# LSTM weights split in smaller turns on GpSimd, two LSTM gates issued earlier, and two pieces of normalisation work moved

**Trace summary.** How to read it: one execution, slowest core, us unless ns; L and a number is a source line. 1 busy time by engine, 2 the same in 40 slices (tenths; PEclk the granted TensorE clock), 3 DMA queues, 4 the chain that set the end, 5 groups by cost and what they waited for, 6 DMA issues and landing times.

```text
span 461.8 us, 8052 instructions
## 1 busy us (share of the span) xinstructions
PE 437.6 (95%) x2568; PEld 383.4 (83%) x2568; DVE 379.1 (82%) x973; ACT 324.5 (70%) x635; POOL 76.8 (17%) x182
## 2 busy tenths in 40 slices
PE   6579999979998999999989999999999999999995
PEld 5358888879997999999968888899999988887874
DVE  3799999986778887788776888888888788888895
ACT  3479999966787678788666687667667675565452
POOL 5758840330319200000000000000000000000000
PEclk9689999989999999999999999999999999999998
DMA  8900000000000000000000000000000000002116
GB/s 244 334 40 1 2 2 1 0 1 0 1 1 2 0 0 0 0 0 1 0 0 2 0 2 0 0 1 2 0 1 0 2 1 1 0 23 70 45 48 182
DMA packets 14075, 11.68 MB, mean 25 GB/s; under 512 B 982, under 2 KB 12252, under 8 KB 13788
## 3 DMA queue, kind: packets, MB, share of 16 engines
q1 hardware_dynamic: 11404, 9.97, 7.1%
q10 hardware_dynamic: 2640, 1.33, 1.1%
HBM read 7.10 MB, written 4.19 MB: 24 GB/s over the span
## 4 chain that ended last, share of the span: by engine, by line
PE 71%; DVE 17%; ACT 3%; DMA 3%; issue 3%; DVEq 1%; SPq 1%; ACTq 0%
PE ps L985 47%; PE ps L1107 12%; PE ps L1111 6%; DVE score L716 4%; DVE score L682 4%; DMA xs<-in_x 3%; DVE xs L730 2%; PE ps L965 2%; DVE stats L672 2%; ACT work L609 1%; ACT v_norm L504 1%; PE ps L948 1%; PE ps L1055 1%; PE ps L1029 1%; PE ps L1025 1%
## 5 line engine op out<-in xcount | busy, mean ns | idle before, releaser
L609 ACT ACTIVATE work<-ps,bl 128x512 f32<-128x512 f32 (+2 forms) x204 | 111.0, 628 | 30.8 <-PE ps L1111 23.4
L985 PE MATMUL ps<-h_hi,wl_hi 128*128 128x512 f32 (+3 forms) x252 | 94.7, 376 | 4.0 <-DVE h_lo L776 3.2
L985 PE MATMUL ps<-h_hi,wl_lo 128*128 128x512 f32 (+3 forms) x252 | 94.0, 373 | 0.0
L985 PE MATMUL ps<-h_lo,wl_hi 128*128 128x512 f32 (+3 forms) x252 | 94.0, 373 | 0.0
L599 ACT ACTIVATE work<-work 128x512 f32<-128x512 f32 (+2 forms) x56 | 31.5, 570 | 44.5 <-DVE work L860 33.7
L985 PEld LDWEIGHTS ps<-h_hi,wl_hi 128*128 128x128 f32 x252 | 47.6, 189 | 11.6 <-issue 3.1
L985 PEld LDWEIGHTS ps<-h_lo,wl_hi 128*128 128x128 f32 x252 | 47.8, 190 | 7.6
L504 ACT ACTIVATE v_norm<-xs,shift,scale 128x128 f32 (+1 forms) x128 | 52.6, 487 | 1.5 <-POOL shift L406 1.5
L985 PEld LDWEIGHTS ps<-h_hi,wl_lo 128*128 128x128 f32 x252 | 47.7, 189 | 6.5
L1107 PE MATMUL ps<-s_hi,wl_hi 128*128 128x512 f32 (+2 forms) x144 | 51.9, 362 | 0.0
L1107 PE MATMUL ps<-s_hi,wl_lo 128*128 128x512 f32 (+2 forms) x144 | 51.4, 359 | 0.0
(11 more groups left out here) (136 smaller groups left out, 975.3 us busy)
## 6 DMA issues: line engine op xcount, KB each, us to landing
result<-xs SPq DMA_DIRECT2D x12, 256.0 KB, 2.3
work<-in_w_ih_t SPq DMA_DIRECT2D x1, 1024.0 KB, 9.8
work<-in_w_hh_t SPq DMA_DIRECT2D x1, 1024.0 KB, 8.7
xs<-in_x SPq DMA_DIRECT2D x2, 256.0 KB, 3.6
xs<-in_x SPq DMA_DIRECT2D x1, 512.0 KB, 7.8
result<-xs SPq DMA_DIRECT2D x4, 128.0 KB, 2.4
result<-xs ACTq DMA_DIRECT2D x4, 128.0 KB, 2.8
adj_raw<-in_adj ACTq DMA_DIRECT2D x1, 256.0 KB, 6.7
```

Source lines behind the costliest of these rows:

```text
L609: nc.scalar.activation(lw[:, par, g, 0:cols], ps[:, 4 * par + g, 0:cols], ACT.Tanh if g == G else ACT.Sigmoid, bias=bl[:, (p - 1) * GATES ...
L985: ins = nc.tensor.matmul(dst, a, b, start=start and n_ == 0, stop=stop and n_ == 2)
```

**Old kernel.**

| | before |
|---|---|
| median of 3 runs (lowest to highest) | 462.01 us (460.8 to 462.74) |
| profiled execution, its own time | 463.6 us |
| profiled execution, span | 461.8 us |
| TensorE busy | 437.6 us (95%) |
| VectorE busy | 379.1 us (82%) |
| ScalarE busy | 324.5 us (70%) |
| GpSimd busy | 76.8 us (17%) |
| mean granted TensorE clock | 0.979 |
| chain that ended last | PE 71%, DVE 17%, ACT 3%, DMA 3%, issue 3% |

**Task.**

```python
def _lstm_last(Wih, Whh, bih, bhh, xs):            # xs [N, p, H]
    def step(carry, x_t):
        h, c = carry
        g = x_t @ Wih.T + h @ Whh.T + bih + bhh
        i, f, gg, o = jnp.split(g, 4, axis=-1)
        c = sigmoid(f) * c + sigmoid(i) * tanh(gg)
        h = sigmoid(o) * tanh(c)
        return ((h, c), None)
    ...
# layer 0
h = relu(layernorm(x))
Wh = h @ W
e = leaky_relu(Wh @ a1 [:, None] + Wh @ a2 [None, :], 0.2)
x = x + softmax(where(adj == 0, -inf, e)) @ Wh
# layer 1
h = relu(layernorm(x))
h = relu(adj @ (h @ Wg0 + bg0))
h = relu(adj @ (h @ Wg1 + bg1))
for p in range(1, 5):
    wins = h[:, :nw * p].reshape(B * nw, p, H)
    h[:, arange(nw) * p + (p - 1)] = _lstm_last(Wih[p-1], Whh[p-1], bih[p-1], bhh[p-1], wins)
x = x + h
```

**Change tried.** GpSimd splits the weights of the two- to four-step LSTMs in twelve half-matrix turns; each turn waits for a pair of the one-step LSTM (pairs 1, 1, 2, 3, 4, 4, 5, 6, 7, 7, 8, 9), where before only the first turn waited. TensorE issues the input products of gates I and G of round 0, half 0, ahead of the one-step product of the last pair instead of behind it. In phase A, VectorE takes eight of the first layer norm's statistics at the end of tick 1 instead of the end of tick 0, that is behind the scores of the first pair. ScalarE does the second layer norm of the first pair between two operations of phase A's tick 16 instead of behind that tick.

```diff
-            def split_weights(p, m):
+            def split_weights(p, m, c):
                 i, j = (p - 1) // 2, (p - 1) % 2
-                for c in range(2):
-                    g = slice(c * 2 * D, (c + 1) * 2 * D)
-                    done(nc.gpsimd.tensor_copy(wl_of[0][i][:, j, m, g], wraw[:, m, p - 1, g]))
-                    ins = nc.gpsimd.tensor_tensor(wl_of[1][i][:, j, m, g], wraw[:, m, p - 1, g],
-                                                  wl_of[0][i][:, j, m, g].bitcast(fp32), ALU.subtract)
-                ins.then_inc(wl_ok, 1)
+                g = slice(c * 2 * D, (c + 1) * 2 * D)
+                done(nc.gpsimd.tensor_copy(wl_of[0][i][:, j, m, g], wraw[:, m, p - 1, g]))
+                done(nc.gpsimd.tensor_tensor(wl_of[1][i][:, j, m, g], wraw[:, m, p - 1, g],
+                                             wl_of[0][i][:, j, m, g].bitcast(fp32), ALU.subtract))
...
-            pool.wait_ge(one_lo, 1)
-            for n_, (p, m) in enumerate((p, m) for p in range(2, SKIPS + 1) for m in range(2)):
-                split_weights(p, m)
-                pool.wait_ge(wl_ok, n_ + 2)
+            for n_, (p, m, c) in enumerate((p, m, c) for p in range(2, SKIPS + 1) for m in range(2) for c in range(2)):
+                pool.wait_ge(one_lo, 1 + 3 * n_ // 4)
+                split_weights(p, m, c)
+            nc.gpsimd.nop().then_inc(wl_ok, 1)
...
+            def second_norm(t):                                  # ScalarE
+                act.wait_ge(ln_ok, t + (PAIRS + 1))
+                normalise(1, t, range(4), b_v)
+
             def phase_a(t, ph, live):
                 behind = (t - 1, ph - 1, lambda s: live(s + 1))
                 early_a(*behind)
                 first_norm(t, ph, live)
+                if isinstance(t, int) and t == PAIRS:
+                    act.wait_ge(a_T, PAIRS)
+                    second_norm(0)
                 late_a(*behind)
...
-                if live(0):
-                    after(act, b_lo[0], t, 0)
-                    if isinstance(t, int) and t == 0:
-                        act.wait_ge(a_T, PAIRS)
-                    act.wait_ge(ln_ok, t + (PAIRS + 1))
-                    normalise(1, t, range(4), b_v)
+                if live(0) and not (isinstance(t, int) and t == 0):
+
+                    act.wait_ge(b_lo[0], t)
+                    second_norm(t)
...
-                if isinstance(t, int) and t < 4:                 # VectorE, end of phase_a
-                    first_statistics(FIRST + 1 + t // 2, t % 2)
+                if isinstance(t, int) and 1 <= t < 4:
+
+                    for part in ((0, 1), (0,), (1,))[t - 1]:
+                        first_statistics(FIRST + 1 + t // 2, part)
...
+            def gate_of_window(r, k, par, g, stop):              # TensorE
+
+                v = (window_cols(h_hi, r, par, k), window_cols(h_lo, r, par, k))
+                return product(like_window(ps[:, 4 * par + g, :], r, par), weights(steps_of(r), 0, g), v, True, stop)
+
             def phase_b(t, ph, live):
                 if live(5):
...
+                    if isinstance(t, int) and t == PAIRS + 4:
+
+                        pe.wait_ge(wl_ok, 2)
+                        for s in range(1, 4):
+                            pe.wait_ge(b_lo[s], PAIRS)
+                        pe.wait_ge(one_lo, 4)
+                        for g in (I, G):
+                            gate_of_window(0, 0, 0, g, True).then_inc(c_gate[0], 1)
                     pe.wait_ge(b_lo[4], t - 4)
...
                         for g in gates:
+                            if (r, k, par) == (0, 0, 0) and g in (I, G):
+                                continue
...
-                            ins = product(like_window(ps[:, 4 * par + g, :], r, par), weights(p, 0, g), v, True, k == 0)
+                            ins = gate_of_window(r, k, par, g, k == 0)
```

More of the change, by code:

```diff
@@ L458, in _ @@
             nc.gpsimd.nop().then_inc(adjP_ok, 1)
-            def split_weights(p, m):
+            def split_weights(p, m, c):
                 i, j = (p - 1) // 2, (p - 1) % 2
-                for c in range(2):
-                    g = slice(c * 2 * D, (c + 1) * 2 * D)
-                    done(nc.gpsimd.tensor_copy(wl_of[0][i][:, j, m, g], wraw[:, m, p - 1, g]))
-                    ins = nc.gpsimd.tensor_tensor(wl_of[1][i][:, j, m, g], wraw[:, m, p - 1, g],
-                                                  wl_of[0][i][:, j, m, g].bitcast(fp32), ALU.subtract)
-                ins.then_inc(wl_ok, 1)
+                g = slice(c * 2 * D, (c + 1) * 2 * D)
+                done(nc.gpsimd.tensor_copy(wl_of[0][i][:, j, m, g], wraw[:, m, p - 1, g]))
+                done(nc.gpsimd.tensor_tensor(wl_of[1][i][:, j, m, g], wraw[:, m, p - 1, g],
+                                             wl_of[0][i][:, j, m, g].bitcast(fp32), ALU.subtract))
             pool.wait_ge(lstm_w_in, 32)
-            split_weights(1, 0)
-            pool.wait_ge(wl_ok, 1)
+            split_weights(1, 0, 0)
+            split_weights(1, 0, 1)
+            nc.gpsimd.nop().then_inc(wl_ok, 1)
             for c in range(4):
@@ L582, in phase_b @@
                     nc.scalar.activation(dst, ps[:, s - 1, :], ACT.Copy if s in (1, 3) else ACT.Relu).then_inc(b_hi[s], 1)
-                if live(0):
-                    after(act, b_lo[0], t, 0)
-                    if isinstance(t, int) and t == 0:
-                        act.wait_ge(a_T, PAIRS)
-                    act.wait_ge(ln_ok, t + (PAIRS + 1))
-                    normalise(1, t, range(4), b_v)
+                if live(0) and not (isinstance(t, int) and t == 0):
+                    act.wait_ge(b_lo[0], t)
+                    second_norm(t)
             ticks(act, 5, 4, phase_a, beside=phase_b, lag=1)
             ticks(act, 6, 1, phase_b, first=BESIDE)
-            act.wait_ge(wl_ok, 2 * SKIPS - 1)
+            act.wait_ge(wl_ok, 2)
             def cell_tanh(r, k, par):
@@ L989, in parts, with weights @@
                 return s_hi[:, s, :], s_lo[:, s, :]
+            def weights(p, m, g):
+                c = slice(g * D, (g + 1) * D)
+                return wl(0, p, m)[:, c], wl(1, p, m)[:, c]
+            def gate_of_window(r, k, par, g, stop):
+                v = (window_cols(h_hi, r, par, k), window_cols(h_lo, r, par, k))
+                return product(like_window(ps[:, 4 * par + g, :], r, par), weights(steps_of(r), 0, g), v, True, stop)
             def phase_b(t, ph, live):
@@ L1045, in _ @@
             ticks(pe, 6, 1, phase_b, first=BESIDE)
-            def weights(p, m, g):
-                c = slice(g * D, (g + 1) * D)
-                return wl(0, p, m)[:, c], wl(1, p, m)[:, c]
             def transpose_pair(q):
@@ L1061, in _ @@
                 if r == 0:
-                    pe.wait_ge(wl_ok, 2 * SKIPS - 1)
+                    pe.wait_ge(wl_ok, 2)
                     for s in range(1, 5):
@@ L1081, in _ @@
                         a_n = acts_before(r, k) - 1
-                        v = (window_cols(h_hi, r, par, k), window_cols(h_lo, r, par, k))
                         for g in gates:
+                            if (r, k, par) == (0, 0, 0) and g in (I, G):
+                                continue
                             if g in seen and (r, k) != (0, 0):
```

**Outcome.** New time over old: 0.9893, so faster.

| | before | after |
|---|---|---|
| median of 4 runs (lowest to highest) | 462.17 us (460.8 to 462.74) | 456.9 us (454.64 to 459.05) |
| ratio of the times, 95% interval | | 0.9893 [0.9871, 0.9916] |
| profiled execution, its own time | 463.6 us | 457.53 us |
| profiled execution, span | 461.8 us | 455.7 us |
| TensorE busy | 437.6 us (95%) | 438.3 us (96%) |

The ratio is 4.9 us of 462.17 (3.9 to 6.0 by the interval). The two profiled spans differ by 6.1 us, and TensorE's work did not change: it is as busy as before, VectorE 5 us less. The profiled execution of the kernel before (463.6 us) is slower than its slowest timed run, so the profiles show more than the times give.

What follows compares the result with a forecast made beforehand. TensorE sets the end from phase B on, losing time only to late low parts from VectorE; VectorE's scores pace the start. 462.0 - 3.5 - 1.1 - 1.0 = 456.4 us; predicted 456.5, between 454.9 and 459.2.

Steps and rivals of the forecast that it cites:

- Splitting the weights: Phase B, two ticks beside GpSimd's weight splits: of 3.58 us lost, nearly all comes back with spread turns, 3.5 us.
- Two gates early: End of phase B: six products fill TensorE's 1.41 us idle before the last pair's product; 1.1 us gained.
- Statistics behind the scores: Kernel start: statistics moved behind the first scores return ahead of the next pair's; half of 2.1 us counted, 1.0 us.
- The early second norm: First pair's second layer norm, earlier on ScalarE: fills its idle time but delays an eviction next to it; 0 us.
- The way to the other side: Phase B: turns meet SBUF operations; nine ticks lose 0.9 us each, 8.1 replacing 3.6; time 464.4 us; slower had chance 0.03.

**Why the prediction was right.**

Forecast were 456.5 us and a gain from three terms; measured are 456.9 us, 1.07% less than before [0.84 to 1.29%]. The main cause is the spread of GpSimd's weight splits: that edit alone took 457.99 us (ratio 0.9921), and taking it out of the changed kernel brought 3.0 us back (ratio 0.9957 against 0.9893).

**Splitting the weights: 3.5 us forecast, 3.59 in the profiles, 3.0 to 3.6 in the times. Right in cause and size.** In the kernel before, twelve half-matrices were split without a pause and met VectorE's operations whose two inputs lie in SBUF: three multiplies took 1.78 us instead of 0.82, the low part of the convolution came late, and TensorE waited. That it is the meeting and not the lack of pauses was shown by turns that were spread over nine ticks too but placed beside those operations: the multiplies took 1.58 to 1.81 us again and 2.9 us of the ticks were lost. Operations that read PSUM kept their 0.67 to 0.69 us beside GpSimd's turns. The Trainium skill's page "SBUF — State Buffer", section "SBUF: two separate sides", says that GpSimd and VectorE exclude each other, for a whole instruction, when VectorE runs an operation in a 2-port mode, or one with two SBUF inputs against a GpSimd operation that reads SBUF. The trace agrees, with 1.78 against 0.82 us for three multiplies with two SBUF inputs and 0.68 us unchanged for subtractions with one input in PSUM; at the start of the kernel a small VectorE operation with two SBUF inputs, 0.16 to 0.25 us long where the two did not meet, ended 0.03 us behind a GpSimd operation of 1.26 us.

The prediction counted the 3.58 us as one loss to late low parts. The trace says that nearly half of it is the clock: TensorE waits 1.80 us, and soon behind the wait its matmuls run at half the clock, 0.63 us apiece in place of 0.40. TensorE's timeline of the kernel before:

```profile
147.58 0.49 PE L985 MATMUL ps<-h_hi,wl_hi 128*128 x1 [1.80 <-DVE h_lo L776]
...
148.73 0.63 PE L985 MATMUL ps<-h_hi,wl_lo 128*128 x1
```

The granted clock of two stretches of 5 us of the kernel before, in the third column from the end:

```profile
145.00:150.00 5.00, 3.20 (x14) 2.49 (x13) 4.96 (x8) 4.44 (x11) 4.62 (x8) 0.85 0.00 2
150.00:155.00 5.00, 5.00 (x31) 4.63 (x30) 4.85 (x8) 2.22 (x4) 2.92 (x5) 0.81 0.00 0
```

With the pause-less turns put back into the changed kernel, TensorE waited twice (1.42 and 0.73 us), kept its full clock, 2.4 GHz, and lost 2.66 us. The granted clock there behind the wait of 1.42 us, in the same columns:

```profile
145.00:150.00 5.00, 5.00 (x35) 4.56 (x34) 4.82 (x8) 2.71 (x6) 4.42 (x9) 1.00 0.00 0
```

From the end of the late wait to the next tick it is 5.56 us in the kernel before (147.58 to 153.14) and 4.03 us behind the wait of 0.73 us at full clock, so the clock is 1.5 us of the 3.59. The same cause costs 2.7 or 3.6 us, by whether the clock falls to its lower level, 1.2 GHz, behind the wait; the two profiles of pause-less turns without a fall show 2.66, the one with it 3.59.

**Two gates early: 1.1 us forecast, 1.06 measured in the profiles. Right.** The wait of 1.41 us ahead of the last pair's product is filled by six matmuls, and a wait of 0.24 us for the last pair's activations is new. With the two gates put back, the wait of 1.41 us came back and the stretch took 1.06 us more. The times could not resolve it.

**Statistics behind the scores: 1.0 us forecast. This term was too large.** The prediction counted that the statistics come back ahead of the next pair's scores and that half of the 2.1 us is kept. At the first pair's scores the gain is real (2.2 us), but at the next pair's it is 0.15 to 0.69 us: sixteen statistics stand between the two in place of eight, and, which the prediction left out, VectorE now comes to its next small operations while GpSimd still splits the adjacency (`adjT_lo`, 1.26 us). In all five profiles with the statistics moved one of its two small operations there took 0.90 to 1.24 us, in the three others neither took more than 0.25. Beyond the scores the term cannot be found. The attention's last-but-two products come 85.20 to 87.54 us behind the landing of the input with the statistics moved, 86.43 to 86.99 with them in the old place; the 1.42 us that the profiles of before and after show at that point are 0.60 us of earlier landing (13.71 to 13.11) and 0.82 us inside that scatter. With the statistics alone put back the kernel took 456.57 us, no longer than the changed one, but the intervals leave 1.6 us either way. What the move is worth at the end of the kernel stays open.

**The early second norm: 0 forecast, 0.4 us where the clock stays up.** The reason given was that the norm fills idle time of ScalarE but delays an eviction. In the profiles of before and after the passage from the attention's products to phase B's steady ticks takes the same 18.98 us; but in both TensorE ran at half its clock there, which hides the difference. At full clock it takes 17.33 to 17.36 us with the early norm (five profiles) and 17.78 without it (one profile, of the kernel with the spread turns alone): with the norm in the old place VectorE splits it later, and TensorE waits 0.32 us for an operand of the attention (`pT`) that ScalarE makes from VectorE's result. Statistics and norm together, with the half-matrix turns left without a pause, gave 2.1 us. Of this about 0.9 is the smaller loss of those turns, if the kernel before loses 3.59 us in its timed runs as in its profile, and about 0.4 the norm; what the rest is stays open, between the statistics, the landing and the clock at the passage to phase B, which fell in some profiles and not in others.

So the sum came out right with two right terms of 4.6 us, one of 1.0 that was too large and one of 0 that was somewhat too small. The turns, by the times, and the gates, by the profiles, account for 4.1 to 4.7 of the 4.9 us. That the forecast lies within 0.4 us of the measured median is in part luck: runs of one kernel scatter by 2 to 4 us, and the gain is known as 3.9 to 6.0 us, with 5.6 forecast.

**The way to the other side** was that the spread turns meet the SBUF operations after all, 8.1 us lost. They did not, and where they were made to, by starting each turn 4 us later in its tick, the ticks lost 2.9 us, not 8.1: a tick has room for the stretch of one half-matrix, and in the main only the three ticks with two lost time, 0.86 us each.

**What to carry to other kernels.**

Before moving GpSimd work, look at what VectorE runs beside it: work that fell beside operations with an input in PSUM cost nothing here, the same work beside operations with two SBUF inputs stretched both engines. Cut such work to pieces that fit the slack of one tick and hang each on the event after which VectorE turns to PSUM. A gain at the head of a pipeline is to be counted at the pipeline's end, in several profiles, before it enters a sum; and work that comes earlier meets other work of its neighbours than before.

**What was not expected of the hardware.**

Behind the same wait of about 2.1 us at the end of the attention TensorE ran at half its clock in the profiles of before and after and at full clock in those of the six other kernels, which is worth 1.6 us (24 matmuls in 4.53 and 4.55 us against 2.90). In the kernel before the clock fell again behind a wait of 1.80 us, while with the pause-less turns put back it held behind one of 1.42. What decides this no run here shows. GpSimd's own operations are stretched in the meetings as VectorE's are: its cast of half a matrix took 0.85 us beside operations with two SBUF inputs, and 0.40 us beside operations that read PSUM.
